# Sequence 1's steps in front of sequence 0's behind the last scan, on every engine

### Which function is being tuned?

```python
x = L0_attn_x
x = _layernorm(x + _L0_attn_ref(x, ...))      # state scan, 128 x 32 states, 256 steps
x = _layernorm(x + _L0_ffn_ref(x, ...))       # FFT, sparse weight, inverse FFT: one linear map
x = _layernorm(x + _L1_attn_ref(x, ...))      # time mix: key, value, gate
x = _layernorm(x + _L1_ffn_ref(x, ...))       # fp4 gate, up and down products

# _L0_attn_ref, one step
h = exp(A * dt_t) * h + (dt_t * x_t) * b_t
y = einsum('bdn,bn->bd', h, c_t) + D_skip * x_t

# _L1_attn_ref
k, v, r = (einsum('btc,dc->btd', x * mix + shifted_x * (1 - mix), W) for each of the three)
kc = exp(minimum(k, 60.0))
kv = kc * v
out = sigmoid(r) * (dconv(kv) / (dconv(kc) + 1e-8))   # dconv: a sum that decays with time
return einsum('btc,dc->btd', out, Wo)

# _L1_ffn_ref: fp4_quant_dequant has blocks of 16 with a scale each
h = silu(fp4_linear(x, w_gate)) * fp4_linear(x, w_up)
return fp4_linear(h, w_down)
```

### What was edited?

The last two items are summed in two batches, each alone, and the gate product of unit 0 stands between the two sums. ScalarE takes the copies of sequence 1's sums and their squares before or among unit 0's steps, and moves unit 0's third squares and norm behind unit 1's key. GpSimd puts the reciprocal roots of units 1 and 2 around unit 0's numerator and gated product. VectorE does two of three rounding steps of the weights first, then unit 0's keys, and moves the nine steps of `quantise_x(0)` from before and among unit 1's steps to the two sides of the last `time_mix`. TensorE runs unit 0's `time_mix_rows` behind the products of units 1 and 2, with one block of 10 idle matmuls in place of three blocks. The value products of units 1 and 2 go to the banks of the two sequences' sums, and the transposes of the up weights to bank 6.

```diff
@@ -64,7 +64,7 @@
 NI = len(ITEMS)
 N0 = NI // NSEQ
 
-BATCHES = [[i, i + 1] for i in range(0, NI, 2)]
+BATCHES = [[i, i + 1] for i in range(0, NI - 2, 2)] + [[NI - 2], [NI - 1]]
 BATCH_OF = [b for b, items in enumerate(BATCHES) for _ in items]
 B0 = BATCH_OF[N0 - 1] + 1
 RED_LAG = 5
@@ -84,7 +84,7 @@
 UNIT_OF = [u for u, (_, _, n) in enumerate(UNITS) for _ in range(n)]
 
 A_BANK, B_BANK = (7, 0, 2), (4, 1, 3)
-V_BANK, V_COL = (Y_BANK[0], A_BANK[1], A_BANK[2]), (0, SEQ, SEQ)
+V_BANK, WARM_BANK = (Y_BANK[0], Y_BANK[1], Y_BANK[0]), 1
 
 G_BANK, UP_BANK = (7, 4, 0, 2), (5, 6, 1, 3)
 
@@ -409,13 +409,13 @@
                 if i == N0 + 6:
                     rsqrt(1, 0, sq2, rs2)
 
-            numerator(0)
-            gated(0)
             rsqrt(0, 1, sq1, rs1)
             rsqrt(0, 2, sq1, rs1)
+            numerator(0)
             rsqrt(1, 1, sq2, rs2)
+            gated(0)
+            rsqrt(1, 2, sq2, rs2)
             rsqrt(2, 0, sq3, rs3)
-            rsqrt(1, 2, sq2, rs2)
             back_on_scales(0, WGU)
             numerator(1)
             gated(1)
@@ -546,7 +546,7 @@
 
             def gate_up_weights():
 
-                for o, b, name, n in ((wgT, UP_BANK[0], 'wgT', 5), (wuT, G_BANK[0], 'wuT', 6)):
+                for o, b, name, n in ((wgT, UP_BANK[1], 'wgT', 5), (wuT, G_BANK[0], 'wuT', 6)):
                     act.wait_ge(p_prep, n)
                     step(nc.scalar.activation(o[:, :], bank[b][:, 0:FF], ACT.Copy), name)
 
@@ -668,24 +668,24 @@
                     x2_rows(0)
 
             x2_out(0)
-            key(0)
-            key_value_first(0)
             y_out(1)
             y_out(2)
-            gate(0)
+            key(0)
             squares1(1)
             squares1(2)
+            key_value_first(0)
+            gate(0)
             squares2(1)
-            squares3(0)
             squares2(2)
             x2_rows(1)
-            x3_rows(0)
             x2_out(1)
             x2_rows(2)
             x2_out(2)
             key(1)
+            squares3(0)
             key_value_first(1)
             gate(1)
+            x3_rows(0)
             key(2)
             key_value_first(2)
             gate(2)
@@ -854,7 +854,7 @@
                 s, c = UNITS[u][0], cols(u)
                 dve.wait_ge(kc_ok, u + 1)
                 dve.wait_ge(v_mm, u + 1)
-                nc.vector.tensor_tensor(kv[s][:, c], kc[s][:, c], bank[V_BANK[u]][:, V_COL[u]:V_COL[u] + c.stop - c.start],
+                nc.vector.tensor_tensor(kv[s][:, c], kc[s][:, c], bank[V_BANK[u]][:, 0:c.stop - c.start],
                                         ALU.mult).then_inc(kv_ok, 1)
 
             def key_value_scan(u):
@@ -966,26 +966,24 @@
                 if i == 5:
                     weight_scales()
                 if i == NI - 1:
-                    clamp(0)
                     if i in VEC_READS:
                         read(i)
+                    clamp(0)
                 if i == N0 + 6:
                     fourier_rows(0)
 
+            rounded_weights(0)
+            rounded_weights(1)
             key_scan(0)
             key_value(0)
             denominator(0)
             key_value_scan(0)
+            fourier_rows(1)
+            fourier_rows(2)
             inverse(0)
-            rounded_weights(0)
+            rounded_weights(2)
             time_mix(0)
-            fourier_rows(1)
-            rounded_weights(1)
-            fourier_rows(2)
-            rounded_weights(2)
-            quantise_x(0, 0, 4)
             clamp(1)
-            quantise_x(0, 4, 6)
             key_scan(1)
             key_value(1)
             denominator(1)
@@ -998,8 +996,9 @@
             denominator(2)
             time_mix(1)
             inverse(2)
+            quantise_x(0, 0, 4)
             time_mix(2)
-            quantise_x(0, 6, X_STEPS)
+            quantise_x(0, 4, X_STEPS)
 
             for step in range(X_STEPS + LEAD):
                 if step < X_STEPS:
@@ -1157,8 +1156,9 @@
             def gate_up_transposes():
 
                 pe.wait_ge(w_pool, 3)
+                pe.wait_ge(kv_ok, 2)
+                weights(bank[UP_BANK[1]], [(f, P, wq[0:n, j * P:(j + 1) * P], n) for j, (f, n) in enumerate(FCH)])
                 pe.wait_ge(x3_ok, TILES_TO[0])
-                weights(bank[UP_BANK[0]], [(f, P, wq[0:n, j * P:(j + 1) * P], n) for j, (f, n) in enumerate(FCH)])
                 weights(bank[G_BANK[0]], [(f, P, wq[0:n, (NFT + j) * P:(NFT + j + 1) * P], n) for j, (f, n) in enumerate(FCH)])
 
             def down_transposes():
@@ -1195,7 +1195,11 @@
             def value_product(u):
                 c = cols(u)
                 pe.wait_ge(x2T_ok, u + 1)
-                product(1, bank[V_BANK[u]][:, V_COL[u]:V_COL[u] + c.stop - c.start], u, v_mm)
+                if u == 1:
+                    pe.wait_ge(y_sb, NU)
+                if u == 2:
+                    pe.wait_ge(kv_ok, 1)
+                product(1, bank[V_BANK[u]][:, 0:c.stop - c.start], u, v_mm)
 
             def key_product(u):
                 c = cols(u)
@@ -1270,25 +1274,25 @@
             x2_transpose(0)
             key_product(0)
             value_product(0)
-            for b in range(summed, len(BATCHES)):
+            for b in range(summed, len(BATCHES) - 1):
                 reduce_batch(b)
             gate_product(0)
+            reduce_batch(len(BATCHES) - 1)
             centred(1)
             centred(2)
-            keep_warm(4, Y_BANK[1])
-            time_mix_rows(0)
-            keep_warm(5, Y_BANK[1])
+            keep_warm(10, WARM_BANK)
             x2_transpose(1)
-            keep_warm(1, Y_BANK[1])
+            key_product(1)
             value_product(1)
-            key_product(1)
             x2_transpose(2)
+            key_product(2)
             gate_product(1)
             value_product(2)
-            key_product(2)
+            time_mix_rows(0)
             gate_product(2)
             gate_up_transposes()
-            keep_warm(3, Y_BANK[1])
+            pe.wait_ge(kv_ok, NU)
+            keep_warm(3, V_BANK[2])
             time_mix_rows(1)
             time_mix_rows(2)
             xq_transpose(0)
```

### What does the profiler show before the change?

How to read it: one execution, slowest core, us unless ns; L and a number is a source line. 1 busy time by engine, 2 the same in 40 slices (tenths; PEclk the granted TensorE clock), 3 DMA queues, 4 the chain that set the end, 5 groups by cost and what they waited for, 6 DMA issues and landing times.

```text
span 116.4 us, 1712 instructions; the slowest of 8 cores (116.1 to 116.4 us)
## 1 busy us (share of the span) xinstructions
PE 84.9 (73%) x527; PEld 52.1 (45%) x527; DVE 100.2 (86%) x165; ACT 62.8 (54%) x192; POOL 77.4 (66%) x104
## 2 busy tenths in 40 slices
PE   5998996825999664866468795774955797799470
PEld 4766884304564421422123253534833455356260
DVE  5389689999889999999999999984999789999800
ACT  4269572997088875484754406454285714314161
POOL 2505376967959986779977871899636704685941
PEclk9999999996569999999955899999997559999999
DMA  3982110011110000000000000000000000000011
GB/s 98 193 279 69 45 45 6 0 35 37 26 40 3 6 3 0 0 0 0 0 0 0 0 0 6 0 0 3 0 0 0 3 0 0 6 0 0 0 45 45
DMA packets 3081, 2.89 MB, mean 25 GB/s; under 512 B 512, under 2 KB 2688, under 8 KB 3072
## 3 DMA queue, kind: packets, MB, share of 16 engines
q1 hardware_dynamic: 3072, 2.78, 9.2%
HBM read 1.73 MB, written 0.26 MB: 17 GB/s over the span
## 4 chain that ended last, share of the span: by engine, by line
DVE 42%; issue 21%; PE 21%; ACT 8%; POOL 5%; POOLq 1%; DVEq 0%; ACTq 0%
PE bank L1025 20%; DVE bank L790 12%; DVE hh L798 7%; ACT av L470 3%; DVE hp L939 3%; DVE hn L941 3%; POOL rstd L351 2%; DVE ham L921 2%; POOL ve L349 2%; DVE hv L917 2%; DVE xn L898 1%; DVE xsc L894 1%; DVE rec L873 1%; DVE hri L926 1%; DVE hp L934 1%
## 5 line engine op out<-in xcount | busy, mean ns | idle before, releaser
L341 POOL TENSOR_TENSOR pp<-hh,crep 128x512 f32<-128x512 f32 x31 | 39.2, 1271 | 12.4 <-DVE hh L798 11.4
L798 DVE TENSOR_TENSOR_SCAN hh<-av,bank 128x512 f32<-128x512 f32 x32 | 38.6, 1209 | 0.0
L470 ACT ACTIVATE av<-bank,asc 128x255 f32<-128x255 f32 x64 | 26.9, 475 | 17.7 <-PE bank L1025 17.6
L1025 PE MATMUL bank<-du,sel 128*128 128x256 bf16 x104 | 19.7, 309 | 13.4 <-DVE hh L798 13.3
L790 DVE TENSOR_TENSOR bank<-bank,brep 128x512 f32<-128x512 f32 x32 | 21.7, 679 | 2.3 <-PE bank L1025 2.3
L1025 PEld LDWEIGHTS bank<-du,sel 128*128 128x128 bf16 x104 | 8.3, 105 | 26.6 <-DVE hh L798 18.9
L1025 PE MATMUL bank<-idle 128*128 128x512 bf16 (+1 forms) x47 | 11.9, 393 | 1.2 <-DVE idle L721 1.2
L1025 PE MATMUL bank<-pp,first 128*32 128x256 f32 x128 | 11.1, 429 | 1.3 <-DVE pp L807 1.3
L1025 PE MATMUL bank<-x2T,wmix 128*128 128x128 f32 (+1 forms) x36 | 6.4, 321 | 2.2 <-ACT x2T L588 2.2
L1025 PEld LDWEIGHTS bank<-idle 128*128 128x128 bf16 x47 | 5.4, 116 | 4.7 <-DVE idle L721 1.2
L1025 PEld LDWEIGHTS bank<-x2T,wmix 128*128 128x128 f32 x36 | 5.0, 190 | 3.6 <-ACT x2T L588 2.9
(11 more groups left out here) (165 smaller groups left out, 179.0 us busy)
## 6 DMA issues: line engine op xcount, KB each, us to landing
du<-part SPq DMA_DIRECT2D x24, 32.0 KB, 1.9
mat<-in_mats SPq DMA_DIRECT2D x1, 640.0 KB, 8.2
wq<-in_wq SPq DMA_DIRECT2D x1, 560.0 KB, 7.1
first<-in_first SPq DMA_DIRECT2D x1, 269.0 KB, 2.9
out_rows<-yo SPq DMA_DIRECT2D x4, 64.0 KB, 1.6
first<-in_first SPq DMA_DIRECT2D x1, 222.0 KB, 3.3
```

The source lines that it names most:

```text
L341: nc.gpsimd.tensor_tensor(seqs(pp[i % NH][:, :]), seqs(hh[i % NH][:, :]), slots(crep, i), ALU.mult).then_inc(read_g, 1)
L470: ins = nc.scalar.activation(a[:, k, 1:SEQ], dt[:, k, 1:SEQ], ACT.Exp, scale=asc[:, g:g + 1])
L798: nc.vector.tensor_tensor_scan(hh[i % NH][:, :], av[i % NB][:, :], bank[U_BANK[i % NU_BANK]][:, :], 0.0, ALU.mult, ALU.add).then_inc(state ...
L1025: return nc.tensor.matmul(o, lhsT, rhs, start=start, stop=stop, **kw)
```

### How long did it take before?

| What | Value |
|---|---|
| median of 3 runs | 118.42 us (118.22 to 120.75) |
| the profiled execution | 118.24 us, span 116.4 us |
| TensorE matmul busy | 84.9 us (73%) |
| VectorE busy | 100.2 us (86%) |
| ScalarE busy | 62.8 us (54%) |
| GpSimd busy | 77.4 us (66%) |
| chain that ended last, by engine | VectorE 42%, issue 21%, TensorE 21%, ScalarE 8%, GpSimd 5% |
| mean granted clock, 8 cores | 0.909 to 0.941 |
| end of the last scan | 70.02 us from the start of the span |

### What did the forecast say?

Behind the last scan a chain through VectorE to unit 0's quantised rows (90.47 us) bounds the end. Rows near 92.5 us, 2.0 later, taken as 1.6 us, give 120.0 us; 8 times in 10 between 118.2 and 121.5.

### What happened to the run time?

The edit cost 7.0% of the run time.

The changed kernel takes 127.39 us (125.78 to 127.74, 4 runs) against 118.41 us before. The ratio is 1.0697, with a 95% interval of 1.0534 to 1.086. It is slower by 7%, or 8.3 us by that ratio (0.0697 x 118.41). The ratio uses the fast runs alone, here those of 125.78 and 127.40 us, because each kernel takes some per cent longer in part of its executions. Every ratio further down is to the kernel before, run again in the same session.

A forecast was written before the change was run, and what follows sets the result against it.

The forecast's parts named there:

- The clamp of unit 1 at 79.1 us instead of 83.74: VectorE behind the last scan: the change frees unit 1's clamp, which comes at 79.1 us instead of 83.74.
- the two reasons given: For unit 1's earlier clamp: VectorE no longer quantises unit 0 first, and the roots of units 1 and 2 come sooner.
- the roots of units 1 and 2 come sooner: GpSimd's reciprocal roots: unit 2's root done near 78.3 us instead of 80.19.
- GpSimd's order gives it back, through the late root and the scales: Unit 0's late third root and the scales (1.81 + 1.50 us) precede unit 1's numerator: 87.0 us instead of 85.95.
- The three products: TensorE: three of the four products that took 2.14 us together before, reckoned at 1.6 us.
- From the numerator to unit 0's quantised rows 5.5 us: VectorE: `time_mix` of unit 1, reciprocal, quantising steps, `time_mix` of unit 2, five more steps; rows ready near 92.5 us.
- may be won back by the rows of unit 1 being ready earlier: End of the kernel: unit 1's earlier rows and overlooked overlap reduce the 2.0 us delay, so 1.6 us is taken.
- The rival of the prediction, 117.3 us: GpSimd reaches the weight scales about 2 us sooner, so unit 1's earlier keys carry through; no separate chance given.

The follow-up runs named there:

- both moves: Changed kernel with the weight scales before unit 0's third root on GpSimd and unit 0's `time_mix_rows` before unit 2's transpose on TensorE; 121.16 us, ratio 1.0216.

### Why the prediction missed

The prediction was slower, 120.0 us with a range to 121.5; measured were 127.39 us. The direction was right, though it had only 0.29 on slower by over 2%. Right too was the way by which the loss comes in, through unit 0's late third root and the weight scales behind it. The start of that way, the durations of TensorE on it and its last leg were wrong.

Times of steps are those of core 1. Its last scan ended at 69.22 us in the changed kernel and at 70.02 us before, so steps of the two are compared by their distance from that end.

**The main cause.** GpSimd executes in order, and the change left the weight scales of gate and up (1.80 + 1.49 us) behind unit 0's third root, which it made late. Unit 1's numerator, which stands behind the scales, moved from 15.93 to 21.52 us behind the last scan, 5.6 us. With the scales alone put in front of that root it came at 18.19 us, and the kernel took 123.24 us, a ratio to before of 1.041 instead of 1.070. That is 3.4 of the 8.3 us, but 2.3 of 7.0 us on the median core (the middle one of all the core spans of a kernel's runs). The second part is TensorE's half clock in the same stretch. With 11 more idle matmuls in addition (8 before unit 1's transpose, 3 before unit 2's) the numerator was back at 15.90 us and the ratio fell to 1.021 (120.83 us). The two together account for 4.9 of 7.0 points, 5.8 us. The half clock bites only because unit 0's root hangs on the products and rows of TensorE: with the scales in front and these rows put ahead of unit 2's transpose, without further idle matmuls, the kernel took 121.16 us (ratio 1.022) though the clock fell on six of its eight cores.

**The clamp of unit 1 at 79.1 us instead of 83.74: right in kind.** It came at 79.27 us, but the closeness is luck of the 0.8 us by which this core was ahead. Counted from the last scan it came at 10.05 us, where 9.1 was forecast and 13.7 had been. Of the two reasons given the first held: before, unit 1's key had been ready at 81.43 us and waited 2.3 us for VectorE's quantising steps. The second, that "the roots of units 1 and 2 come sooner", was wrong: the root of unit 2 was ready 10.53 us behind the last scan instead of 10.17. The key itself came sooner because ScalarE no longer had unit 0's third norm in front of the copy that the key needs (at 77.99 instead of 79.94 us).

**GpSimd's order gives it back, through the late root and the scales: right in kind, too small.** The scales were forecast from 83.7 to 87.0 us, read from the trace of the kernel before. They ran from 87.41 to 90.78 us, and with the 0.8 us by which this core was ahead they began at 88.2. The 4.5 us between the two starts come in three pieces:

- The root of unit 2 was forecast at 78.3 us and was ready at 79.75, with the 0.8 us at 80.55: 2.25 us late. Of that 1.1 us is one step of GpSimd on a 128x1 tile, which took 1.26 us instead of 0.19 while VectorE ran a rounding step of the weights (1.38 us from 77.62 us). The rest was not taken apart.
- The three products took 2.73 us (81.08 to 83.81 us) instead of the 1.6 reckoned, and unit 0's `time_mix_rows` took 1.9 (83.81 to 85.73 us) instead of 1.1, together 1.9 us more. Both durations had been taken from the kernel before, where the granted clock was 1.00 there. Here it was 0.62 from 78 to 87 us on core 1, and 0.50 to 0.73 from 82 to 87 us over the eight cores. This is the step that failed: a duration of TensorE was carried to a stretch whose clock the change itself lowered. With TensorE kept busy by the idle matmuls and nothing else changed, the products took 1.60 us, the numerator came 2.3 us sooner and the kernel took 125.10 us, a ratio of 1.054.
- The rest, 0.3 us, lies in the hand-overs between them.

What made the clock fall is seen ahead of it. TensorE ended its idle matmuls near 75.4 us on that core, stood still for 2.21 us until unit 1's transpose at 77.62 us, and had further gaps of about 0.4 us around unit 2's. The kernel before had idle matmuls and the rows of unit 0 in that place, and with the 11 idle matmuls more the clock held at 1.00 from 78 to 82 us on all eight cores. The Trainium skill, in "TensorE: Matmul & The Clock Gate", section "What's actually happening", says that "the default state is throttled, and activity releases the throttle"; the trace agrees, with 0.50 granted from 90 to 96 us, behind 4.56 us in which TensorE waited for the scaled weights.

**From the numerator to unit 0's quantised rows 5.5 us: nearly right.** It was 5.9 us (90.74 to 96.60 us), against 4.5 before: the steps moved behind `time_mix` cost nearly what was forecast. With the piece before, these rows were 4.9 us later than forecast.

**Some of the loss "may be won back by the rows of unit 1 being ready earlier": wrong.** It went the other way. TensorE's order has the transposes of gate and up, which need the scales, in front of unit 1's `time_mix_rows`. They began at 90.83 us and took 2.87 us at half clock, where they had taken 1.58 us before. The chain that ended last runs through them and not through unit 1's numerator. Unit 1's squares came at 95.88 us instead of 88.56, and the first hidden rows (VectorE's product of gate and up) at 101.81 us instead of 94.94. By the distance from the last scan that is 7.7 us late, and 7.5 us remain at the end of the core's span. I took 0.4 us off the sum for this; it should have added about 0.7.

**The slowest core had no term.** The rest of the 9.0 us between the two medians is a further stretch at half clock near the end on one or two cores, in three of the four runs. In the profiled execution it made cores 0 and 4 1.7 us longer than core 1 behind the last scan (55.6 us against 53.9). The kernel before has single cores of 118.5 to 119.3 us too, beside 116.3, in some of its runs. What brings it on is not shown.

**The range** ended 1.5 us above the forecast, as if the errors of the waits were separate. They were not: a later root makes TensorE wait longer for the scaled weights, the wait lowers the clock, and the next steps take longer. The rival of the prediction, 117.3 us, wanted GpSimd at the scales 2 us sooner than reckoned; it was there 4.5 us later.

The last 2.1% of the loss (1.67 to 2.48%, with the scales in front and the idle matmuls; 1.8 us on the median core) is told by no run of its own. In that kernel's trace unit 1's numerator is where it was before, but unit 2's key still waits on ScalarE behind unit 0's norm (GpSimd idles 1.15 us for it, and the chain that ended last runs through this norm and key) and five quantising steps of unit 0 follow the last `time_mix` instead of three. The rows are ready 22.5 us behind the last scan instead of 20.45. That it is these two is argued from the trace, not shown: no run changed ScalarE's order or the place of these steps.

### What carries over to other kernels?

Where each engine runs its list in order, ask of every long step that waits for nothing (here 3.3 us of weight scales) what stands in front of it: behind a wait it makes that wait longer for all that follows, while in front of it it fills idle time. Before taking a matmul's duration from the old trace, check that the new order leaves TensorE as busy ahead of it, since a gap of 2.2 us was followed here by matmuls that took up to nearly twice as long (2.93 us for twelve instead of 1.60). And forecast errors on a chain that goes round through three engines are to be added up, not taken as independent. Compare steps of two traces by their distance from a step that the change leaves alone: here the last scan alone had moved by 0.8 us on core 1.

### What was unexpected in the hardware?

- VectorE and GpSimd lengthen each other's steps to several times their length. Unit 2's scan of 128x128 took 1.65 us (from 89.41 us) beside GpSimd's second scale step, and 0.45 us in the kernel before (at 87.14 us) with none beside it. GpSimd's 128x1 step took 1.26 us (from 77.80 us) beside a VectorE step with two inputs in SBUF, and 0.19 us (at 76.31 us) beside a reciprocal, which has one. The Trainium skill, in "SBUF — State Buffer", section "Who interferes with whom", says that a VectorE step with two SBUF inputs contends with a GpSimd step that reads SBUF, and that this contention is an exclusive lock; the trace agrees, as the scan ended at 91.06 us, 0.28 us behind the scale step, and the 128x1 step at 79.06 us, 0.06 us behind VectorE's.
- The same gap of 2.21 us ahead of unit 1's transpose was followed by different clocks on different cores. From 78 to 82 us the eight cores had 0.62 to 0.99 in the changed kernel, 0.56 to 1.00 with `time_mix_rows` moved alone, and 0.72 to 1.00 with both moves, though TensorE's list up to unit 1's products is the same in all three. With 18 idle matmuls in place of 10 ahead of it all eight had 1.00.
- The kernel before lost the clock on three of its eight cores as well (0.67, 0.91 and 0.69 from 78 to 82 us), and their spans (116.4, 116.1 and 116.4 us) were those of the others. The low clock cost nothing there, nor on the three cores at 0.72 to 0.75 of the kernel with both moves, whose spans (116.8 us) were the shortest of its eight.
